# Sign, bias and second layer re-dealt between the engines of an embedding-bag MLP on eight cores

## The chip, the cores and the metric

The kernel runs on one Trainium2 chip, the same program on all 8 cores, each on its own 256 of the 2048 input rows. The metric is the time on the device of the slowest core, in microseconds. The kernel before took 47.23 us, the median of three runs (46.99 to 47.34).

## The reference

Each input row is a bag of 100 word numbers. The reference marks the words that occur (once, however often they occur), and sends the row of zeros and ones through two linear layers:

```python
bipr = jnp.zeros((b, n + 1), jnp.float32)
bipr = bipr.at[jnp.arange(b)[:, None], x].set(1.0)
bipr = bipr[:, :-1]
h = bipr @ W1.T + b1          # 5000 words -> 256
return h @ W2.T + b2          # 256 -> 625
```

Everything is float32. Nothing is applied between the layers.

## The kernel before, in words

The 256 rows of a core are two tiles of 128. The vocabulary is 40 slices (KT) of 128 words.

**Counting.** VectorE turns the word numbers into one-hot codes (`make_codes`, L266). TensorE multiplies them, one small matmul for each input row (`count`, L347), into PSUM. 24 rows are a group, so a tile has five groups of 24 rows and one of 8: groups 0 to 5 are tile 0, groups 6 to 11 are tile 1, and group 11 is a short one. The sign of a count is the 0 or 1 that the layer needs. It is written to `hits` by ScalarE (`sign`, L188, a row of the profile at L192), and for the groups listed in `SIGN_DVE` by VectorE (L284, at L288). Before the change that is group 9 alone.

**First layer.** W1 comes from memory in 11 chunks (0 and 1 of two slices, 2 to 10 of four). Each is split into a high part by ScalarE (`split_high`, L186) and a low part by VectorE (`split_low`, L292). One matmul of 512 columns applies both parts of a slice (`first_layer`, L382, profile line L385); the first chunks of tile 0 are done in halves of 256 columns (`high_layer` L372, `low_layer` L379). TensorE's order is written out by hand from L405 to L439: ahead of tile 1's first layer, `wait_signs(1)` waits for all signs of tile 1; then come `first_layer(1, 0)`, `first_layer(1, 1)`, `low_layer(0, 2)` and `first_layer(1, 2)`, and from there the chunks alternate between the tiles up to chunk 7. Last come tile 0's chunks 8, 9, 10, then tile 1's 8, tile 0's two transposes, and tile 1's 9 and 10.

**Between the layers.** When a tile's first layer is done, ScalarE copies the high sums out of PSUM (`copy_high`, L197), VectorE adds the low sums in two halves (`add_low`, L300), TensorE transposes the two halves (L394), and ScalarE adds b1 to both (`add_b1`, L203), which is `ht_sb`. A single semaphore, `ht_ready`, counts these adds, and the second layer waits for both halves.

**Second layer.** `PIECES` cuts the 625 output columns of a tile: 300 and 325 for tile 0, 295, 165 and 165 for tile 1. A piece is two products of 128 (the halves c = 0 and c = 1), which the profile lists as four matmuls (`second_layer`, L396, profile line L401). VectorE adds b2 (`add_b2`, L303, profile line L307) and SP stores the piece (L172). SP issues every DMA of the kernel, in the order of the code; the loads of chunks 8, 9 and 10 wait until `split_low` of chunks 0, 1 and 2 has freed their slots (L164).

Each engine works through its own list in order: ScalarE ends with copy_high(0), add_b1(0), copy_high(1), add_b1(1), and VectorE with add_low(0), add_low(1), and the five `add_b2`.

Of the kernel before, what the change touches and what calls it, by code (L numbers as in the profile page):

```python
# [5 lines left out]
P = 128  # L6
# [6 lines left out]
def bag_mlp_kernel(nc: bass.Bass, x_t: bass.AP, w1_lanes: bass.AP, b1: bass.AP, w2_t: bass.AP, b2: bass.AP,  # L13
# [9 lines left out]
    ALU = mybir.AluOpType  # L23
# [3 lines left out]
    KT, D = w1_lanes.shape[1:]  # L27
# [25 lines left out]
    BUFS = 3  # L53

    CODED = [[(0, 3 * GR), (3 * GR, P)], [(0, 2 * GR), (2 * GR, P)]]
    CUTS = [[0, 300, C], [0, 295, 460, C]]
    PIECES = [(t, cuts[i], cuts[i + 1]) for t, cuts in enumerate(CUTS) for i in range(len(cuts) - 1)]


    SIGN_DVE = [2 * GROUPS - 3]  # L60
    W_FIRST = 4

    ctx = ExitStack()
    with ctx:
# [3 lines left out]
        def sem(name):  # L68
            return ctx.enter_context(nc.semaphore(name))
# [36 lines left out]
        high_copied = sem("high_copied")  # L106
        h_ready = sem("h_ready")
        ht_done = sem("ht_done")
        ht_ready = sem("ht_ready")
        y_done = sem("y_done")  # L110
        y_ready = sem("y_ready")
        stored = sem("stored")
# [32 lines left out]
        def ht_bank(t, c):  # L145
            return counts[:, 2 * t, c, 0:P]
# [35 lines left out]
        @block.scalar  # L182
        def _(act):
            def split_high(c):
                act.wait_ge(w_landed[c], 16)
                nc.scalar.activation(high_of(c), landed_of(c), ACT.Copy).then_inc(high_made, 1)  # L186

            def sign(n):  # L188

                act.wait_ge(counted, n + 1)  # L190
                src, dst = group_of(n)
                nc.scalar.activation(dst, src, ACT.Sign).then_inc(signed, 1)  # L192

            def copy_high(t):

                act.wait_ge(first_done, t + 1)
                nc.scalar.activation(h_sb[:, t, :], h_ps[:, t, 0:D], ACT.Copy).then_inc(high_copied, 1)  # L197

            def add_b1(t):
                act.wait_ge(b1_landed, 16)  # L200
                for c in range(DC):
                    act.wait_ge(ht_done, DC * t + c + 1)
                    nc.scalar.activation(ht_sb[:, t, c, :], ht_bank(t, c), ACT.Identity,  # L203
                                         bias=b1_sb[:, c:c + 1]).then_inc(ht_ready, 1)

            split_high(0)
            split_high(1)
            for n in range(GROUPS):
                sign(n)
            split_high(2)  # L210
            for n in range(GROUPS, 2 * GROUPS):
                if n not in SIGN_DVE:
                    sign(n)
            for c in range(3, NCH):
                split_high(c)
            copy_high(0)
            add_b1(0)
            copy_high(1)
            add_b1(1)

        @block.vector
        def _(dve):
# [72 lines left out]
            def add_low(t):  # L295

                dve.wait_ge(high_copied, t + 1)
                for c in range(DC):
                    half = h_sb[:, t, c * P:(c + 1) * P]
                    nc.vector.tensor_tensor(half, h_ps[:, t, D + c * P:D + (c + 1) * P], half,  # L300
                                            ALU.add).then_inc(h_ready, 1)

            def add_b2(n):  # L303
                t, first, last = PIECES[n]
                dve.wait_ge(b2_landed, 16)
                dve.wait_ge(y_done, n + 1)
                nc.vector.tensor_tensor(y_sb[:, t, first:last], y_bank(n), b2_sb[:, first:last],  # L307
                                        ALU.add).then_inc(y_ready, 1)
# [19 lines left out]
            for c in range(2, NCH):  # L328
                split_low(c)
            add_low(0)  # L330
            add_low(1)
            for n in range(len(PIECES)):
                add_b2(n)

        @block.tensor
        def _(pe):
            def keep_warm(n, halves=0):

                for _ in range(n):
                    nc.tensor.matmul(h_ps[:, 1, 0:D], ident[:, :],  # L340
                                     ident[:, :].unsqueeze(1).broadcast_to([P, D // P, P]), start=True, stop=True)
                for _ in range(halves):
                    nc.tensor.matmul(h_ps[:, 1, 0:P], ident[:, :], ident[:, :], start=True, stop=True)

            LAST = NCH - 3

            def count(n):  # L347
                t, g = divmod(n, GROUPS)

                end = min((g + 1) * GR, P)  # L350
                pe.wait_ge(coded, len(CODED[0]) * t + 1 + sum(r1 < end for _, r1 in CODED[t]))
                if n >= BUFS:

                    assert n - BUFS < min(SIGN_DVE)
                    pe.wait_ge(signed, n - BUFS + 1)
                for r in range(end - g * GR):
                    row, at = g * GR + r, r % BR * KT
                    last = nc.tensor.matmul(counts[:, n % BUFS, r // BR, at:at + KT], codes8[0:M, row, 0:P],  # L358
                                            codes8[0:M, row, P:P + KT], start=True, stop=True)
                last.then_inc(counted, 1)  # L360

            def wait_signs(t):
                by_dve = sum(n < (t + 1) * GROUPS for n in SIGN_DVE)
                pe.wait_ge(signed, (t + 1) * GROUPS - by_dve)
                if by_dve:
                    pe.wait_ge(signed_dve, by_dve)

            def high_layer(t, c):

                wait_high(pe, c)  # L370
                for k in range(CUT[c], CUT[c + 1]):
                    nc.tensor.matmul(h_ps[:, t, 0:D], hits[:, t, k, :], w1_parts[:, k, 0, :],  # L372
                                     start=(k == 0), stop=False, skip_group_check=True)

            def low_layer(t, c):

                pe.wait_ge(low_made, c + 1)
                for k in range(CUT[c], CUT[c + 1]):
                    nc.tensor.matmul(h_ps[:, t, D:2 * D], hits[:, t, k, :], w1_parts[:, k, 1, :],  # L379
                                     start=False, stop=False, skip_group_check=True)  # L380

            def first_layer(t, c):  # L382
                pe.wait_ge(low_made, c + 1)
                for k in range(CUT[c], CUT[c + 1]):
                    last = nc.tensor.matmul(h_ps[:, t, :], hits[:, t, k, :],  # L385
                                            w1_parts[:, k, :, :].rearrange("p a d -> p (a d)"),
                                            start=(k == 0), stop=(k == KT - 1), skip_group_check=True)
                if c == NCH - 1:
                    last.then_inc(first_done, 1)

            def transposes(t):
                for c in range(DC):
                    pe.wait_ge(h_ready, DC * t + c + 1)
                    nc.tensor.transpose(ht_bank(t, c), h_sb[:, t, c * P:(c + 1) * P], ident[:, :]).then_inc(ht_done, 1)  # L394

            def second_layer(n):  # L396
                t, first, last = PIECES[n]
                pe.wait_ge(w2_landed, 16)
                pe.wait_ge(ht_ready, DC * (t + 1))
                for c in range(DC):  # L400
                    mm = nc.tensor.matmul(y_bank(n), ht_sb[:, t, c, :], w2_sb[:, c, first:last],  # L401
                                          start=(c == 0), stop=(c == DC - 1))
                mm.then_inc(y_done, 1)

            pe.wait_ge(ident_made, 2)  # L405
            keep_warm(9, 1)
            for n in range(3):
                count(n)
            keep_warm(1)
            for n in range(3, GROUPS):  # L410
                count(n)
            keep_warm(1)
            count(GROUPS)
            count(GROUPS + 1)
            wait_signs(0)
            for c in range(3):
                high_layer(0, c)
            for n in range(GROUPS + 2, 2 * GROUPS):
                count(n)
            low_layer(0, 0)  # L420
            low_layer(0, 1)
            wait_signs(1)
            first_layer(1, 0)
            first_layer(1, 1)
            low_layer(0, 2)
            first_layer(1, 2)
            for c in range(3, LAST):
                first_layer(0, c)
                first_layer(1, c)
            for c in range(LAST, NCH):  # L430
                first_layer(0, c)
            first_layer(1, LAST)
            transposes(0)
            for c in range(LAST + 1, NCH):
                first_layer(1, c)
            second_layer(0)
            transposes(1)
            for n in range(1, len(PIECES)):
                second_layer(n)  # L439


# [28 lines left out]
```

## Time and profile before

| | |
|---|---|
| median of three runs | 47.23 us (46.99 to 47.34) |
| the profiled execution | 47.12 us |
| its span on the slowest core (7), first to last instruction | 45.3 us |
| spans of the eight cores | 44.7 to 45.3 us |
| TensorE busy | 37.9 us (84%) |
| VectorE busy | 28.3 us (62%) |
| ScalarE busy | 22.2 us (49%) |
| moved by DMA | 7.00 MB, of it 0.64 MB written |

The span is 1.8 us less than the time of that execution; what lies around it is not in the trace. The page has the chain of work that ended last: read from the bottom, each piece of it was released by the one above. Its last piece is an instruction of an engine, so the store behind it, which ends the kernel, has to be read from the DMA issues. In the timeline, a row is a start, a duration, the instruction, how many were merged, and in brackets how long its engine had been idle and what ended that. Consecutive matmuls overlap in the records: each is listed for about 0.4 us while the next one starts 0.23 us later.

### The profile page before, as it was taken

The page shows a single profiled execution, that of the slowest core. Times are in us where ns is not written, and L with a number is a line of the kernel's source. Part 1 is how long each engine was busy: PE and PEld are TensorE (multiplying, and loading weights), DVE is VectorE, ACT ScalarE, POOL GpSimd, SP SyncE. Part 2 cuts the span into 40 slices and gives each one's busy share as a digit, 9 for nine tenths or more (in the row PEclk, how much of TensorE's full clock was granted, in tenths as well). Part 3 has the DMA queues.
Part 4 walks back from the last instruction along what each step waited for, and adds up shares of the span by engine and source line. Part 5 has one row for each costly group of instructions (what it writes and reads, how often), then busy time and mean ns, then how long its engine had stood idle before and what let it go on. Part 6 is the DMA issues. An engine that isn't in the chain of part 4 may idle for free.

```text
span 45.3 us, 958 instructions; the slowest of 8 cores (44.7 to 45.3 us)
## 1 busy us (share of the span) xinstructions
PE 37.9 (84%) x392; PEld 31.2 (69%) x392; DVE 28.3 (62%) x66; ACT 22.2 (49%) x29; POOL 0.7 (2%) x6
## 2 busy tenths in 40 slices
PE   0699995699999999699999999999999999991000
PEld 0578883695959998488888888888867867790000
DVE  0029999999999969959999790982021044463000
ACT  3700503199999999999945809710035035000000
POOL 3200000000000000000000000000000000000000
PEclk9999999999999999999999999999999999999999
DMA  0289979710027899899999989840000000335300
GB/s 0 65 186 253 136 195 325 242 76 14 0 29 163 220 278 343 264 293 271 235 351 293 235 294 338 317 176 22 0 0 0 0 0 0 136 122 191 117 0 0
DMA packets 2978, 7.00 MB, mean 154 GB/s; under 512 B 442, under 2 KB 1182, under 8 KB 2974
## 3 DMA queue, kind: packets, MB, share of 16 engines
q1 hardware_dynamic: 2974, 6.95, 53.8%
q8 instruction: 3, 0.05, 0.4%
q14 instruction: 1, 0.01, 0.1%
HBM read 6.31 MB, written 0.64 MB: 153 GB/s over the span
## 4 chain that ended last, share of the span: by engine, by line
PE 59%; DVE 22%; DMA 5%; ACT 3%; issue 1%; DVEq 0%
PE h_ps L385 37%; DVE codes L277 12%; PE counts L401 8%; PE counts L358 7%; DMA x_sb<-x_t 5%; DVE planes L261 4%; ACT hits L192 3%; PE h_ps L372 3%; PE counts L394 2%; PE h_ps L401 1%; PE h_ps L379 1%; DVE index L234 1%; DVE wrap L240 1%; DVE place L256 1%; DVE y_sb L307 1%
## 5 line engine op out<-in xcount | busy, mean ns | idle before, releaser
L385 PE MATMUL h_ps<-w_parts,hits 128*128 128x512 f32 x72 | 17.1, 393 | 0.4 <-ACT hits L192 0.4
L385 PEld LDWEIGHTS h_ps<-w_parts,hits 128*128 128x128 f32 x72 | 13.4, 189 | 3.2 <-ACT hits L192 0.6
L186 ACT ACTIVATE w_parts<-w_raw 128x1024 fp32r<-128x1024 f32 (+1 forms) x11 | 10.5, 986 | 7.7 <-DMA w_raw<-w_lanes 7.7
L292 DVE TENSOR_TENSOR w_parts<-w_raw,w_parts 128x1024 fp32r<-128x1024 f32 (+1 forms) x11 | 12.0, 1126 | 2.3 <-ACT w_parts L186 2.3
L192 ACT ACTIVATE hits<-counts 128x960 fp32r<-128x960 f32 (+1 forms) x11 | 8.8, 893 | 1.1 <-PE counts L358 1.0
L358 PEld LDWEIGHTS counts<-codes 100*128 100x128 fp8e4 x256 | 6.8, 95 | 2.3 <-DVE codes L277 2.1
L340 PE MATMUL h_ps<-ident 128*128 128x256 f32 x22 | 7.0, 473 | 1.5 <-POOL ident L179 1.5
L358 PE MATMUL counts<-codes 100*128 100x40 fp8e4 x256 | 7.3, 179 | 1.2 <-DVE codes L277 0.9
L277 DVE TENSOR_SCALAR codes<-planes 100x288 int32<-100x288 int32 (+6 forms) x32 | 8.1, 336 | 0.0
L340 PEld LDWEIGHTS h_ps<-ident 128*128 128x128 f32 x22 | 5.0, 241 | 2.4 <-POOL ident L179 1.5
L300 DVE TENSOR_TENSOR h_sb<-h_ps,h_sb 128x128 f32<-128x128 f32 x4 | 1.0, 286 | 5.5 <-ACT h_sb L197 5.5
L401 PE MATMUL counts<-w_sb,ht_sb 128*128 128x300 f32 (+3 forms) x16 | 4.0, 392 | 0.0
L401 PEld LDWEIGHTS counts<-w_sb,ht_sb 128*128 128x128 f32 x16 | 2.8, 189 | 0.8
L197 ACT ACTIVATE h_sb<-h_ps 128x256 f32<-128x256 f32 x2 | 0.8, 386 | 5.0 <-PE h_ps L385 5.0
L307 DVE TENSOR_TENSOR y_sb<-counts,b_sb 128x300 f32<-128x300 f32 (+3 forms) x4 | 1.8, 441 | 1.7 <-PE counts L401 1.6
L261 DVE TENSOR_TENSOR planes<-one,place 100x432 int32<-100x432 int32 (+3 forms) x4 | 2.1, 554 | 0.0
L203 ACT ACTIVATE ht_sb<-counts,b_sb 128x128 f32<-128x128 f32 x4 | 1.3, 366 | 1.6 <-PE counts L394 1.6
L233 DVE TENSOR_SCALAR wrap<-x_sb 100x256 int32<-100x256 int32 x1 | 0.3, 294 | 2.2 <-DMA x_sb<-x_t 2.2
L186 ACT ACT_TABLE_LOAD x1 | 1.3, 1283 | 0.7 <-PEq L463 0.7
L288 DVE TENSOR_SCALAR hits<-counts 128x960 fp32r<-128x960 f32 x1 | 1.2, 1158 | 0.4 <-PE counts L358 0.4
L379 PE MATMUL h_ps<-w_parts,hits 128*128 128x256 f32 x8 | 1.4, 291 | 0.0
L372 PE MATMUL h_ps<-w_parts,hits 128*128 128x256 f32 x8 | 1.3, 304 | 0.0
(23 smaller groups left out, 9.6 us busy)
## 6 DMA issues: line engine op xcount, KB each, us to landing
w_raw<-w_lanes SPq DMA_DIRECT2D x9, 512.0 KB, 7.8
w_sb<-w_t SPq DMA_DIRECT2D x1, 625.0 KB, 10.8
w_raw<-w_lanes SPq DMA_DIRECT2D x2, 256.0 KB, 4.7
b_sb<-b SPq DMA_DIRECT2D x1, 312.5 KB, 10.7
y<-y_sb SPq DMA_DIRECT2D x2, 82.5 KB, 3.3
y<-y_sb SPq DMA_DIRECT2D x1, 162.5 KB, 2.2
y<-y_sb SPq DMA_DIRECT2D x1, 150.0 KB, 2.3
y<-y_sb SPq DMA_DIRECT2D x1, 147.5 KB, 2.7
```

What stands on the lines that cost most here:

```text
L186: nc.scalar.activation(high_of(c), landed_of(c), ACT.Copy).then_inc(high_made, 1)
L192: nc.scalar.activation(dst, src, ACT.Sign).then_inc(signed, 1)
L261: return step(nc.vector.tensor_tensor(planes[0:M, t, :, r0:r1, :], one[0:M, :].unsqueeze(2).unsqueeze(3).broadcast_to([M, PAIRS, r1 - r0, 2]),
L277: last = nc.vector.tensor_scalar(codes[0:M, r0:r1, :].rearrange("m r (j b i) -> m b r j i", b=BITS, i=2)[:, b, :, 0:used, :], planes[0:M, ...
L292: nc.vector.tensor_tensor(low_of(c), landed_of(c), high_of(c).bitcast(fp32), ALU.subtract).then_inc(low_made, 1)
L307: nc.vector.tensor_tensor(y_sb[:, t, first:last], y_bank(n), b2_sb[:, first:last], ALU.add).then_inc(y_ready, 1)
L340: nc.tensor.matmul(h_ps[:, 1, 0:D], ident[:, :], ident[:, :].unsqueeze(1).broadcast_to([P, D // P, P]), start=True, stop=True)
L358: last = nc.tensor.matmul(counts[:, n % BUFS, r // BR, at:at + KT], codes8[0:M, row, 0:P], codes8[0:M, row, P:P + KT], start=True, stop=True)
L372: nc.tensor.matmul(h_ps[:, t, 0:D], hits[:, t, k, :], w1_parts[:, k, 0, :], start=(k == 0), stop=False, skip_group_check=True)
L379: nc.tensor.matmul(h_ps[:, t, D:2 * D], hits[:, t, k, :], w1_parts[:, k, 1, :], start=False, stop=False, skip_group_check=True)
L385: last = nc.tensor.matmul(h_ps[:, t, :], hits[:, t, k, :], w1_parts[:, k, :, :].rearrange("p a d -> p (a d)"), start=(k == 0), stop=(k == ...
L401: mm = nc.tensor.matmul(y_bank(n), ht_sb[:, t, c, :], w2_sb[:, c, first:last], start=(c == 0), stop=(c == DC - 1))
```

## The change

`SIGN_DVE` becomes groups 9 and 11, so VectorE also signs the short group 11. Tile 1's output is cut in two pieces (340 and 285 columns) where there were three. `ht_ready` becomes two semaphores, one for each half; ScalarE adds b1 to half 0 and VectorE to half 1. The order of TensorE's tail changes: tile 0's transposes go into the middle of tile 1's chunk 9, tile 0's first piece into the middle of chunk 10, and tile 0's second piece is done in parts around tile 1's transposes. VectorE adds b2 to piece 0 ahead of `add_low(1)`. W1's loads, the counting, and the amount of matmul columns stay as they are.

```diff
-    CUTS = [[0, 300, C], [0, 295, 460, C]]
+    CUTS = [[0, 300, C], [0, 340, C]]
-    SIGN_DVE = [2 * GROUPS - 3]
+    SIGN_DVE = [2 * GROUPS - 3, 2 * GROUPS - 1]
-        ht_ready = sem("ht_ready")
+        ht_ready = [sem(f"ht_ready{c}") for c in range(DC)]
...
             def add_b1(t):                                   # ScalarE
                 act.wait_ge(b1_landed, 16)
-                for c in range(DC):
-                    act.wait_ge(ht_done, DC * t + c + 1)
-                    nc.scalar.activation(ht_sb[:, t, c, :], ht_bank(t, c), ACT.Identity,
-                                         bias=b1_sb[:, c:c + 1]).then_inc(ht_ready, 1)
+                act.wait_ge(ht_done, DC * t + 1)
+                nc.scalar.activation(ht_sb[:, t, 0, :], ht_bank(t, 0), ACT.Identity,
+                                     bias=b1_sb[:, 0:1]).then_inc(ht_ready[0], 1)
...
+            def add_b1(t):                                   # VectorE
+                dve.wait_ge(b1_landed, 16)
+                dve.wait_ge(ht_done, DC * t + DC)
+                nc.vector.tensor_scalar(ht_sb[:, t, 1, :], ht_bank(t, 1), b1_sb[:, 1:2], None,
+                                        ALU.add).then_inc(ht_ready[1], 1)
...
             add_low(0)
+            add_b1(0)
+            add_b2(0)
             add_low(1)
-            for n in range(len(PIECES)):
+            add_b1(1)
+            for n in range(1, len(PIECES)):
                 add_b2(n)
...
-            def first_layer(t, c):
+            def first_layer(t, c, part=slice(None)):
                 pe.wait_ge(low_made, c + 1)
-                for k in range(CUT[c], CUT[c + 1]):
+                for k in range(CUT[c], CUT[c + 1])[part]:
...
+            def half_piece(n, c, a=0, b=None):
+                t, first, last = PIECES[n]
+                b = last - first if b is None else b
+                pe.wait_ge(w2_landed, 16)
+                pe.wait_ge(ht_ready[c], t + 1)
+                mm = nc.tensor.matmul(y_bank(n)[:, a:b], ht_sb[:, t, c, :], w2_sb[:, c, first + a:first + b],
+                                      start=(c == 0), stop=(c == DC - 1), skip_group_check=True)
+                if c == DC - 1 and b == last - first:
+                    mm.then_inc(y_done, 1)
...
             first_layer(1, LAST)
-            transposes(0)
-            for c in range(LAST + 1, NCH):
-                first_layer(1, c)
+            first_layer(1, LAST + 1, slice(0, CHUNK // 2))
+            transpose(0, 0)
+            transpose(0, 1)
+            first_layer(1, LAST + 1, slice(CHUNK // 2, CHUNK))
+            first_layer(1, LAST + 2, slice(0, CHUNK // 2))
             second_layer(0)
-            transposes(1)
-            for n in range(1, len(PIECES)):
+            first_layer(1, LAST + 2, slice(CHUNK // 2, CHUNK))
+            half_piece(1, 0)
+            half_piece(1, 1, 0, 160)
+            transpose(1, 0)
+            half_piece(1, 1, 160)
+            transpose(1, 1)
+            for n in range(2, len(PIECES)):
                 second_layer(n)
```

## Rows read from the trace of the kernel before

**Rows 1.** The head of the profile's page: the span.

```profile
span 45.3 us, 958 instructions; the slowest of 8 cores (44.7 to 45.3 us)
```

**Rows 2.** The chain that ended last, in order of time: start us, us, what.

```profile
20.57 13.61 PE h_ps L385 x60
...
34.17 0.42 PE counts L394 x2
34.59 1.86 PE h_ps L385 x8
36.45 1.01 PE counts L401 x4
37.46 0.32 PE counts L394 x2
37.78 2.65 PE counts L401 x12
40.44 0.57 PE h_ps L401 x4
...
41.10 0.33 DVE y_sb L307
```

**Rows 3.** The DMA issues, stores only, each window apart: size, us to landing.

```profile
y<-y_sb SPq DMA_DIRECT2D x1, 162.5 KB, 2.2
...
y<-y_sb SPq DMA_DIRECT2D x1, 147.5 KB, 2.7
...
y<-y_sb SPq DMA_DIRECT2D x1, 82.5 KB, 3.5
```

**Rows 4.** The timeline of SP, issues of the second, third and last store.

```profile
39.52 0.34 SPq L172 DMA_DIRECT2D y<-y_sb  x1
...
40.48 0.33 SPq L172 DMA_DIRECT2D y<-y_sb  x1
...
41.46 0.33 SPq L172 DMA_DIRECT2D y<-y_sb  x1
```

**Rows 5.** The timeline of ScalarE and TensorE where tile 1's first layer begins.

```profile
17.52 0.97 ACT L192 ACTIVATE hits<-counts 128x960 fp32r<-128x960 f32 x1
...
18.39 0.43 ACT L192 ACTIVATE hits<-counts 128x320 fp32r<-128x320 f32 x1
...
18.88 0.50 PE L385 MATMUL h_ps<-w_parts,hits 128*128 128x512 f32 x1 [0.36 <-ACT hits L192]
```

**Rows 6.** Groups by line and shape: busy us, mean ns of one, idle before.

```profile
L385 PE MATMUL h_ps<-w_parts,hits 128*128 128x512 f32 x72 | 17.1, 393 | 0.4 <-ACT hits L192 0.4
...
L288 DVE TENSOR_SCALAR hits<-counts 128x960 fp32r<-128x960 f32 x1 | 1.2, 1158 | 0.4 <-PE counts L358 0.4
...
L307 DVE TENSOR_TENSOR y_sb<-counts,b_sb 128x325 f32<-128x325 f32 x1 | 0.5, 498 | 0.9 <-PE counts L401 0.9
...
L307 DVE TENSOR_TENSOR y_sb<-counts,b_sb 128x165 f32<-128x165 f32 x1 | 0.3, 331 | 0.1
```

**Rows 7.** The timeline of VectorE and TensorE around chunk 2 of W1.

```profile
16.90 1.16 DVE L288 TENSOR_SCALAR hits<-counts 128x960 fp32r<-128x960 f32 x1 [0.36 <-PE counts L358]
...
17.98 1.21 DVE L292 TENSOR_TENSOR w_parts<-w_raw,w_parts 128x1024 fp32r<-128x1024 f32 x1
...
19.92 0.28 PE L379 MATMUL h_ps<-w_parts,hits 128*128 128x256 f32 x1
```

**Rows 8.** The timeline of VectorE: the last chunk's low part.

```profile
29.71 1.23 DVE L292 TENSOR_TENSOR w_parts<-w_raw,w_parts 128x1024 fp32r<-128x1024 f32 x1 [0.20 <-ACT w_parts L186]
```

**Rows 9.** The timeline between tile 1's two layers.

```profile
36.29 0.92 PE L401 MATMUL counts<-w_sb,ht_sb 128*128 128x300 f32 x3
...
36.49 0.39 ACT L197 ACTIVATE h_sb<-h_ps 128x256 f32<-128x256 f32 x1 [1.36 <-PE h_ps L385]
36.91 0.29 DVE L300 TENSOR_TENSOR h_sb<-h_ps,h_sb 128x128 f32<-128x128 f32 x1 [2.70 <-ACT h_sb L197]
...
37.30 0.48 PE L394 MATMUL counts<-ident,h_sb 128*128 128x128 f32 x2
...
37.68 0.37 ACT L203 ACTIVATE ht_sb<-counts,b_sb 128x128 f32<-128x128 f32 x1 [0.81 <-PE counts L394]
```

More of the change, by code:

```diff
@@ L387, in first_layer, with transpose, second_layer @@
                                             start=(k == 0), stop=(k == KT - 1), skip_group_check=True)
-                if c == NCH - 1:
+                if k == KT - 1:
                     last.then_inc(first_done, 1)
-            def transposes(t):
-                for c in range(DC):
[L393 to L403, printed above, removed]
+            def transpose(t, c):
+                pe.wait_ge(h_ready, DC * t + c + 1)
+                nc.tensor.transpose(ht_bank(t, c), h_sb[:, t, c * P:(c + 1) * P], ident[:, :]).then_inc(ht_done, 1)
+            def half_piece(n, c, a=0, b=None):
[7 more added lines that the diff above has]
+                    mm.then_inc(y_done, 1)
+            def second_layer(n):
+                for c in range(DC):
+                    half_piece(n, c)
             pe.wait_ge(ident_made, 2)
```

## The prediction

> **What bounds the kernel now.** The page's head gives the span to be explained, 45.3 us [rows 1]. The execution took 47.12 us, so 1.8 us lie around the span and are carried along unchanged. The sum below is against 47.12 us. The median of the runs is 47.23, 0.11 above it, and that is added at the end.
>
> The view to read first is the chain of waits in order of time [rows 2]. From 20.57 us it is TensorE alone, one matmul of 512 columns every 0.227 us (13.61 / 60), until the last add of b2 at 41.10. So whatever makes TensorE's long stretch begin earlier moves everything behind it, and each stall in its tail is paid in full. A wait before 20.57 counts too if it is TensorE's: the idle 0.36 us at 18.88 is such a one [rows 5].
>
> The chain stops at an instruction, and the store behind it must be read elsewhere. The last store is issued at 41.46 [rows 4] and lands 3.5 us later [rows 3], at about 44.95; the span ends 0.4 us after that. So three limits follow one another: the handover at 18.8, TensorE's tail from 34.17 to 41.01, and 3.5 us of store. The change touches all three.
>
> The stores are what I look at longest. The second, 162.5 KB issued at 39.52, lands after 2.2 us, at 41.7. The third, 147.5 KB issued at 40.48, lands after 2.7, at 43.2. The last, only 82.5 KB, takes 3.5 [rows 3, 4]. A smaller store takes longer because it comes behind others: they pile up. Behind the second landing, the remaining 312.5 KB in three stores need 44.95 - 41.7 = 3.2 us.
>
> **Part 1: VectorE signs group 11.** Now ScalarE ends group 10's sign at 18.49 and group 11's at 18.82, and TensorE starts at 18.88 [rows 5]. Without the second sign ScalarE is ready 0.33 us earlier. VectorE's sign of 320 elements is not in the trace; its price is bounded by the sign of 960 (1158 ns) and the add of 325 columns (498 ns), and the two adds give a slope, (498 - 331) / 160 = 1.04 ns per column [rows 6], so 1158 - 640 x 1.04 = 0.49 us. It takes the place where `split_low(2)` starts now, 17.98 [rows 7], and ends at 18.47. Both engines are done at about 18.49, and TensorE gains 0.33 there.
>
> Most of that doesn't last. `split_low(2)` is queued behind the new sign and comes 0.41 us later (0.49 less the 0.08 by which VectorE's instructions overlap: 16.90 + 1.16 against 17.98). It ends at 17.98 + 0.41 + 1.21 = 19.60. TensorE needs it for `low_layer(0, 2)`, now at 19.92 and then at 19.59. After the end of what it waits for, TensorE's weight load needs 0.05 us (18.82 to 18.88), and a matmul right behind a late load is 0.11 longer than its like (0.50 against 393 ns, [rows 5, 6]). So that matmul really runs from 19.60 + 0.16 = 19.76: of the 0.33 us **0.16 stay**. The bounds are 0.33, if the stall is hidden, and 0, if VectorE's new sign starts 0.2 us late and the handover waits for it.
>
> The later `split_low(2)` also makes SP issue chunk 10's load and the loads of b1, W2 and b2 0.4 us later. I cost that at nothing. Chunk 10's low part starts at 29.71 and is done at 30.94 [rows 8], while tile 0's matmuls of that chunk are the eighth to fifth before the transposes, so they start near 34.0 - 8 x 0.227 = 32.2: 1.2 us of cover, of which the 0.16 takes a little. If it were gone, the price is what the load is later by, at most 0.4.
>
> **Part 2: TensorE's tail.** The matmul columns are the same. Twelve matmuls for 785 columns take 2.65 us [rows 2], 3.38 ns per column of a whole piece; a half costs half. The split of piece 1 adds two listed matmuls and the missing third cut takes four away, worth 0.01 together. What moves is the stalls:
> - Tile 0's transposes now take 0.42 against tile 1's 0.32 [rows 2], because they wait for `add_low(0)`. With two matmuls more in front (0.45) the wait is covered: -0.10.
> - Tile 1's way to its first transpose. The first layer's matmuls leave room for the next one at 36.29, and the transpose starts at 37.30: 1.01 us, made of ScalarE's copy, VectorE's add and their waits [rows 9]. Now piece 0 covers it exactly. Then piece 0 is already done, and the cover is half 0 of piece 1 (325 columns, 0.55) and 160 columns of half 1 (0.27 to 0.28): 0.83. **+0.18**.
> - From the transpose to `ht_ready`. The transpose starts at 37.30, ScalarE's add runs from 37.68 to 38.05 [rows 9], and with 0.16 for the late load as above, the next matmul can run 0.91 after the transpose. Now 325 columns (1.1 us) cover it. Then it is the rest of piece 1 (165 columns of one half, 0.28) and two transposes (0.32): 0.60. **+0.31**.
> - VectorE's add of b1 to half 1 isn't in the trace. By its nearest row, the add of 128 columns that takes 0.29 [rows 9], it is ready 0.44 + 0.38 + 0.29 = 1.11 after the first transpose, while half 0 of piece 2 keeps TensorE until 0.91 + 0.57. Hidden, by 0.15 after the load's lead of 0.23; up to 0.1 if it takes as long as ScalarE's 0.37 and starts late. `add_b2(0)`, ahead of `add_low(1)` on VectorE, ends about 0.3 us before ScalarE's copy does and delays nothing.
>
> TensorE's stream ends 0.38 us later by this (-0.10 + 0.18 + 0.31 - 0.01). The last add of b2 has 285 columns and takes 331 + 120 x 1.04 = 456 ns: +0.12. With the 0.16 of part 1 the last store is issued at 41.46 + 0.38 + 0.12 - 0.16 = **41.80, 0.34 later than now**.
>
> **Part 3: four stores for five.** Carried through in the same way, piece 0's store is issued near 37.3 and is gone before the others. The second (162.5 KB) goes out at 39.64: VectorE must first add b1. The third (170 KB) follows at 40.9, the last (142.5 KB) at 41.80. I see two ways to read its landing off the rows.
> - The nearest row in size and distance is the present third store: 147.5 KB, 0.96 us behind one of 162.5 KB, landing after 2.7 [rows 3, 4]. Then the end is 41.80 + 2.7 = 44.5, which is 0.45 earlier than now.
> - The distances of landings. From the second to the third now 1.45 us (147.5 KB in one store), from the third to the last 1.76 (165 KB in two). A price for each store and each KB that fits both is 0.16 and 0.0088. Then 170 KB take 1.65 and 142.5 KB 1.41, and behind a second landing at 41.8 the end is 44.86: 0.09 earlier.
>
> I take the middle, 0.27 earlier, because the new third store is larger and a little closer than its model: 47.12 - 0.27 = 46.85, and with the 0.11 to the median 46.96. I lean a little to the first reading, the one that rests on a store as it was, and say **46.9 us**.
>
> **The rivals.**
> - **Case A, the forecast** (46.7 to 47.15, chance 0.48): as above.
> - **Case B, the pile dissolves** (0.20). The last store takes 2.2 as the second does, which had a free queue ahead: 41.80 + 2.2 = 44.0, 0.95 earlier, 46.3; or 2.5 and more of the handover's gain, 46.5. For it: the slow landings are those of the two small stores in quick succession. Against it: the third store, with room ahead, already takes 2.7.
> - **Case C, bytes alone set the end** (0.17). Behind the second landing there are 312.5 KB before (147.5 + 82.5 + 82.5) and after (170 + 142.5). If only they count, the end moves with the second store, 0.12 later: 47.35. For it: the fixed share per store is small in the second reading. Against it: 162.5 KB landed in 2.2 us, and the last two small stores took 1.76 for 165 KB.
> - **Case D, slower** (0.15). The place is the last store. If its 3.5 us come from being the last one while all cores write, and not from its size or from its forerunners, they stay, and the 0.34 us by which it is issued later are paid in full: 47.6; with none of part 1's gain 47.7 to 47.8. It decides from a landing over 3.15 us. Against it: landings grow in steps from store to store, 2.2, 2.7, 3.5.
>
> The Trainium skill, "DMA: Bandwidth & Descriptors", section "Anatomy of one DMA — SWDGE (gpsimd) path", has a rule that speaks for D: a DMA costs about 2.0 us whatever its size and bytes / 436 GB/s on top. By it the last store would go from 2.2 to 2.3 us and the change would cost 0.34 + 0.14, giving 47.7. The row of 3.5 us for 82.5 KB is not what that formula gives. The same page, section "Latency and other measured facts", says that the fixed part is smaller where the memory is less loaded, which speaks for A and B.
>
> **How the numbers follow.** A difference under 1%, 0.47 us, is about what a measurement of this kernel can't tell from none; the borders are 46.76 and 47.70. Faster by more: all of B and a third of A, 0.20 + 0.16 = 0.36. Slower by more: most of D, 0.12. Within: the rest, 0.52. The range goes from 46.35 (B's bulk) to 47.6 (D's middle) and leaves out about 0.05 below and 0.10 above. It holds the unknown costs: 0 to 0.33 at the handover, up to 0.1 for VectorE's add.
>
> **What would show it.** TensorE's first 512-column matmul starts at 18.55, then the low matmuls of chunk 2 wait for VectorE. The page shows idle time at tile 1's transposes (0.2) and at piece 2's first weights (0.3, released by ScalarE's add of b1), and none at tile 0's transposes. SP's last issue stands at 41.8 and lands in 2.6 to 3.0 us. The prediction is wrong if TensorE has no idle time in the tail, if the last issue is before 41.5, or if the last landing still takes 3.3 or more.

## The result, and the profile after

The changed kernel takes 46.83 us (median of 20 runs, 46.36 to 47.30), the kernel before 47.37 us (median of 20, 46.99 to 47.63). The ratio is 0.9886, with an interval of 0.9864 to 0.9908: 1.1% or 0.54 us faster. The forecast was 46.9 us. The page after, its head and its stores:

```profile
span 44.9 us, 957 instructions; the slowest of 8 cores (44.3 to 44.9 us)
...
L410 PE MATMUL counts<-w_sb,ht_sb 128*128 128x300 f32 (+5 forms) x18 | 4.9, 401 | 0.2 <-ACT ht_sb L202 0.2
L410 PEld LDWEIGHTS counts<-w_sb,ht_sb 128*128 128x128 f32 x18 | 3.2, 188 | 1.4 <-issue 0.4
...
y<-y_sb SPq DMA_DIRECT2D x1, 170.0 KB, 2.1
y<-y_sb SPq DMA_DIRECT2D x1, 162.5 KB, 2.2
y<-y_sb SPq DMA_DIRECT2D x1, 150.0 KB, 1.9
y<-y_sb SPq DMA_DIRECT2D x1, 142.5 KB, 2.7
```

The span is 0.4 us shorter than [rows 1]. The last store has 142.5 KB instead of 82.5 and lands after 2.7 us instead of 3.5 [rows 3]. On this core that is the whole gain, for TensorE and VectorE end later than before, as the chain in order of time shows (start us, us, what):

```profile
20.43 14.09 PE h_ps L394 x62
34.52 0.22 PE counts L402 x2
34.74 0.93 PE h_ps L394 x4
35.67 1.01 PE counts L410 x4
36.68 0.45 PE h_ps L394 x2
37.13 0.82 PE counts L410 x4
37.95 0.32 PE counts L402
38.27 0.02 issue
38.30 0.02 ACTq L201
38.31 0.05 issue
38.36 0.38 ACT ht_sb L202
38.73 0.14 issue
38.87 2.35 PE counts L410 x8
...
41.32 0.46 DVE y_sb L313
```

Where the chain of before was TensorE without a break [rows 2], it now leaves TensorE at 38.27, goes through ScalarE's add of b1, and comes back at 38.87. The last add starts at 41.32 instead of 41.10. The store goes out at 41.80 (timeline of SP):

```profile
39.55 0.34 SPq L172 DMA_DIRECT2D y<-y_sb  x1
...
40.90 0.33 SPq L172 DMA_DIRECT2D y<-y_sb  x1
...
41.80 0.33 SPq L172 DMA_DIRECT2D y<-y_sb  x1
```

The early parts drift against each other: the sign of group 9 on VectorE (16.90 in [rows 7]) starts anywhere from 16.6 to 17.3 us on the cores of these kernels. So in what follows, issue times are also counted from the start of that sign, as a mean over the eight cores of one execution. The landing column is the mean time from the last issue to its landing. Each kernel is compared with runs of the kernel before on the same chip; those medians were 47.27 us for e1 to e4, 46.85 for e5 to e8, and 46.84 for e9 and e10. The ratios leave out the slower executions that every kernel has now and then, so they are not quite the quotients of the medians.

| kernel | last issue | lands after | ratio (interval) |
|---|---|---|---|
| before | 24.53 | 3.21 | 1 |
| changed | 24.92 | 2.38 | 0.9886 (0.9864 to 0.9908) |
| e1 sign of group 11 alone | 24.40 | 3.20 | 0.9984 (0.9955 to 1.0014) |
| e2 340 and 285 columns alone | 24.65 | 2.76 | 0.9879 (0.9843 to 0.9915) |
| e3 both of these | 24.52 | | 0.9853 (0.9811 to 0.9895) |
| e4 changed, piece 0 as cover | 24.31 | 2.55 | 0.9789 (0.9752 to 0.9825) |
| e5 last two pieces in one store | 24.54 | 2.18 | 0.9854 (0.9809 to 0.9899) |
| e8 changed, with three pieces | 24.76 | 2.85 | 1.0021 (0.9989 to 1.0053) |
| e9 e4 with e5's store | 24.21 | 2.21 | 0.9773 (0.9739 to 0.9808) |
| e10 e2, last store in two | 25.03 | 2.71 | 1.0120 (1.0070 to 1.0169) |

Mean issue times repeat to about 0.02 us where the kernels are alike, and the cores of one execution lie within 0.06 us of each other. The exception is core 7 of the changed kernel, which issues at 25.20 where the other seven do at 24.85 to 24.89; without it the mean is 24.88. Its TensorE had to wait for the last chunk of W1 (weight load, and the VectorE instruction that released it):

```profile
32.27 0.19 PEld L394 LDWEIGHTS h_ps<-w_parts,hits 128*128 128x128 f32 x1 [0.46 <-DVE w_parts L291]
...
31.00 1.22 DVE L291 TENSOR_TENSOR w_parts<-w_raw,w_parts 128x1024 fp32r<-128x1024 f32 x1 [0.53 <-ACT w_parts L186]
```

On the other seven cores that instruction ends between 30.2 and 31.2 and TensorE doesn't wait.

Landings repeat less well: issue and landing together give the changes from before that the ratios give only within 0.6 us (e10: 0.0 in the trace, +0.56 timed; e5: -1.0 and -0.7). Where they differ the ratio decides. In e3's profiled execution two cores land after 3.1 us and six after 2.1 to 2.4, so its mean is left out.

### The profile page after: what moved, and what is told of

Same layout as the page of the kernel before. It is cut to its first block, busy times and chain, and to the rows that moved or that the text cites. A ratio compares the mean times of both kernels' runs of the same rounds, so it can differ in the third digit from the quotient of the medians.

```text
span 44.9 us, 957 instructions; the slowest of 8 cores (44.3 to 44.9 us)
## 1 busy us (share of the span) xinstructions
PE 39.0 (87%) x390; PEld 31.5 (70%) x390; DVE 29.1 (65%) x68; ACT 21.5 (48%) x26; POOL 0.7 (2%) x6
## 4 chain that ended last, share of the span: by engine, by line
PE 61%; DVE 23%; DMA 5%; issue 2%; ACT 1%; DVEq 0%; ACTq 0%
PE h_ps L394 37%; DVE codes L276 12%; PE counts L410 9%; PE counts L367 8%; DMA x_sb<-x_t 5%; DVE planes L260 4%; PE h_ps L388 3%; PE h_ps L381 3%; PE counts L402 1%; DVE y_sb L313 1%; DVE index L233 1%; DVE wrap L239 1%; ACT ht_sb L202 1%; DVE place L255 1%; DVE wrap L232 1%
## 5 line engine op out<-in xcount | busy, mean ns | idle before, releaser
L349 PE MATMUL h_ps<-ident 128*128 128x256 f32 x22 | 7.9, 520 | 1.5 <-POOL ident L179 1.5
L349 PEld LDWEIGHTS h_ps<-ident 128*128 128x128 f32 x22 | 5.6, 268 | 2.6 <-POOL ident L179 1.5
L410 PE MATMUL counts<-w_sb,ht_sb 128*128 128x300 f32 (+5 forms) x18 | 4.9, 401 | 0.2 <-ACT ht_sb L202 0.2
L287 DVE TENSOR_SCALAR hits<-counts 128x960 fp32r<-128x960 f32 (+1 forms) x2 | 1.6, 824 | 0.4 <-PE counts L367 0.4
L202 ACT ACTIVATE ht_sb<-counts,b_sb 128x128 f32<-128x128 f32 x2 | 0.7, 367 | 2.0 <-PE counts L402 2.0
L306 DVE TENSOR_SCALAR ht_sb<-counts,b_sb 128x128 f32<-128x128 f32 x2 | 0.7, 351 | 1.5 <-PE counts L402 1.5
L388 PE MATMUL h_ps<-w_parts,hits 128*128 128x256 f32 x8 | 1.5, 304 | 0.0
## 6 DMA issues: line engine op xcount, KB each, us to landing
y<-y_sb SPq DMA_DIRECT2D x1, 142.5 KB, 2.7
```

What stands on the lines that cost most here:

```text
L287: nc.vector.tensor_scalar(dst, src, 0.0, None, ALU.is_gt).then_inc(signed_dve, 1)
L349: nc.tensor.matmul(h_ps[:, 1, 0:D], ident[:, :], ident[:, :].unsqueeze(1).broadcast_to([P, D // P, P]), start=True, stop=True)
L410: mm = nc.tensor.matmul(y_bank(n)[:, a:b], ht_sb[:, t, c, :], w2_sb[:, c, first + a:first + b], start=(c == 0), stop=(c == DC - 1), skip_g ...
```

## The experiments

The theory (theory 1 in the expectations): the gain is the stores' alone (fewer, larger, further apart), half of the gain at the handover is lost again to `split_low(2)`, and the new tail of TensorE costs time. Its rivals are in the expectations.

**e1, the sign of group 11 alone**

```diff
-    SIGN_DVE = [2 * GROUPS - 3]
+    SIGN_DVE = [2 * GROUPS - 3, 2 * GROUPS - 1]
```

> The kernel before with one part of the change: VectorE signs groups 9 and 11. Theory 1 (a later split_low(2) takes back half of the handover's gain): TensorE's first 512-column matmul starts 0.28 to 0.33 us earlier, the last store is issued 0.16 us earlier, at 41.3 on a core where it now goes at 41.46, and the ratio is 0.9966. Rival (the gain is kept whole): 0.33 us, ratio 0.993. Rival (it is lost behind split_low or the loads): ratio 1.000. The last landing should stay at 2.9 to 3.5 us, since the stores' sizes and distances are as they were.

The last issue comes 0.13 us earlier (24.53 to 24.40), close to the 0.16 expected. The ratio can't tell 0.9966 from 1; it does exclude 0.993, the whole 0.33 us. In the changed kernel the mechanism can be read from the timeline (TensorE's matmuls and weight loads, VectorE):

```profile
18.60 0.47 PE L394 MATMUL h_ps<-w_parts,hits 128*128 128x512 f32 x1
...
18.01 0.49 DVE L287 TENSOR_SCALAR hits<-counts 128x320 fp32r<-128x320 f32 x1
...
18.42 1.22 DVE L291 TENSOR_TENSOR w_parts<-w_raw,w_parts 128x1024 fp32r<-128x1024 f32 x1
...
19.69 0.19 PEld L388 LDWEIGHTS h_ps<-w_parts,hits 128*128 128x128 f32 x1 [0.36 <-DVE w_parts L291]
```

The first wide matmul starts at 18.60, 0.28 earlier than in [rows 5] (0.30 on the mean of the cores, counted from the sign of group 9). VectorE's sign takes 0.49 us, `split_low(2)` starts at 18.42 instead of 17.98, and the weight load of `low_layer(0, 2)` has to wait for its end at 19.64: the row ends with the engine it waited for.

**e2, tile 1 in 340 and 285 columns alone**

```diff
-    CUTS = [[0, 300, C], [0, 295, 460, C]]
+    CUTS = [[0, 300, C], [0, 340, C]]
```

> The kernel before with tile 1's output in 340 and 285 columns instead of 295, 165 and 165. TensorE's tail is as before and the last add is 0.12 us longer, so the last store is issued 0.11 us later, near 41.57. Theory 1 (two small stores in quick succession are what lands late): the last store lands after 2.4 to 2.7 us instead of 2.9 to 3.5, the end is 0.5 to 0.65 us earlier, ratio 0.986 to 0.990. Rival (bytes alone set the end): ratio 0.998 to 1.003. Rival (the last store takes over 3 us whatever its size): ratio 1.002 to 1.005.

The last issue is 0.12 us later, and yet the ratio is 0.9879. This one line gives what the whole change gives (0.9886). Both rivals would have put it at 0.998 or above.

**e3, e1 and e2 together** (both diffs, TensorE's tail as before)

> The kernel before with the sign of group 11 on VectorE and tile 1 in 340 and 285 columns, but the order of TensorE's tail and b1 on ScalarE as before. Theory 1 (the new tail costs 0.39 us of TensorE's time and gives nothing back): the last store is issued at 41.4 and lands after 2.4 to 2.7, so the kernel is 0.3 to 0.4 us faster than the changed one, ratio 0.980 to 0.983. Rival (piece 0 stored 0.8 us earlier is what thins out the stores): the last landing stays at 2.8 or more and the ratio is 0.988 or higher, like the changed kernel's 0.9886 or worse.

The last issue is at 24.52, 0.36 us ahead of the seven cores of the changed kernel that go together (24.88), so the new tail costs TensorE 0.36 us, close to the 0.39 of the forecast. e8 against e1, the same step with three pieces, gives 0.36 too (24.76 and 24.40). The time is less clear: 0.9853 lies between theory 1's 0.980 to 0.983 and the rival's 0.988, and its interval touches both. e4 and e8 decide.

**e4, piece 0 as cover.** The changed kernel with its tail partly undone:

```diff
-            first_layer(1, LAST + 2, slice(0, CHUNK // 2))
+            first_layer(1, LAST + 2)
             second_layer(0)
-            first_layer(1, LAST + 2, slice(CHUNK // 2, CHUNK))
-            half_piece(1, 0)
-            half_piece(1, 1, 0, 160)
             transpose(1, 0)
-            half_piece(1, 1, 160)
             transpose(1, 1)
-            for n in range(2, len(PIECES)):
+            for n in range(1, len(PIECES)):
...
             add_b1(0)
-            add_b2(0)
             add_low(1)
+            add_b2(0)
             add_b1(1)
```

> The changed kernel with one part of its tail undone: piece 0 again runs after all of tile 1's chunk 10, directly ahead of both transposes of tile 1, and piece 1 whole behind them; VectorE adds b2 to piece 0 between add_low(1) and its add of b1. Tile 0's transposes stay in the middle of chunk 9. Theory 1: the two stalls of 0.18 and 0.31 us vanish, tile 0's transposes stay covered (0.1), the last store is issued near 41.3 and the kernel is 0.4 to 0.5 us faster than the changed one, ratio 0.978 to 0.981. Rival (the stores set the end): the last landing grows by what the issue gains, ratio 0.987 to 0.990.

0.9789, as theory 1 had it. Its interval lies wholly below the changed kernel's. The chain of e4:

```profile
20.69 14.11 PE h_ps L394 x62
34.80 0.22 PE counts L402 x2
35.02 1.39 PE h_ps L394 x6
36.41 1.01 PE counts L410 x4
37.41 0.32 PE counts L402 x2
37.73 3.22 PE counts L410 x12
...
41.05 0.46 DVE y_sb L313
```

The chain stays on TensorE to the end: the transposes are followed by matmuls at once, and ScalarE's add no longer appears. What remains of the new tail is its good part, tile 0's transposes inside chunk 9, at 0.22 us instead of 0.42 [rows 2]. The last issue is 0.61 us earlier than in the changed kernel (0.57 without core 7). The landing is 0.17 longer (2.55 for 2.38), which leaves 0.44; timed it is 0.46 (0.97%). Beside e3, which has the old tail, e4's last issue is 0.21 earlier, and that is the 0.20 of tile 0's transposes. So b1's second half on VectorE, which no run has by itself, shows no gain of its own here.

**e5, the last two pieces in one store.** The kernel before; only the list of stores changes:

```diff
-            for n, (t, first, last) in enumerate(PIECES):
-                sp.wait_ge(y_ready, n + 1)
+            STORES = [(1, PIECES[0]), (2, PIECES[1]), (3, PIECES[2]), (5, (1, 295, C))]
+            for n, (t, first, last) in STORES:
+                sp.wait_ge(y_ready, n)
...
-            sp.wait_ge(stored, 16 * len(PIECES))
+            sp.wait_ge(stored, 16 * len(STORES))
```

> The kernel before, with nothing changed on the compute engines; only the last two pieces (82.5 KB each) are stored by one DMA of 165 KB, issued when the last one is ready. The last issue stays where it is (41.4 on the mean of the cores), the bytes are the same, and the first 82.5 KB go out 0.56 us later than before. Theory 1 (two small stores in quick succession land late, 3.2 us on the mean): one store lands after 2.4 to 2.8, 0.4 to 0.7 us earlier, ratio 0.985 to 0.992. Rival (bytes alone, as they come): it can only be later than before, ratio 1.000 to 1.010. Rival (the last store takes over 3 us whatever its size): ratio 0.998 to 1.003.

0.9854, with the compute engines untouched and the last issue at the same place (24.54). Holding back the first 82.5 KB by half a microsecond and sending them with the rest makes the kernel 0.7 us faster. No price per byte can do that. The store lands after 2.18 on the mean, sooner than the 2.4 to 2.8 that I expected. The page's stores, against 3.5 in [rows 3]:

```profile
y<-y_sb SPq DMA_DIRECT2D x1, 165.0 KB, 2.2
y<-y_sb SPq DMA_DIRECT2D x1, 162.5 KB, 2.2
y<-y_sb SPq DMA_DIRECT2D x1, 150.0 KB, 2.1
y<-y_sb SPq DMA_DIRECT2D x1, 147.5 KB, 2.2
```

**e6 and e7, the last store alone.** In both, SP waits for the last `y_ready` and issues that one store; all other stores are left out, on every core, and with them most of the output. e6 is the kernel before, e7 is e4; each ran once.

> The kernel before without its first four stores: only the last piece (82.5 KB) is written, so most of the output is left out. Theory 1 (it waits behind the others): it lands 1.7 to 2.1 us after its issue instead of 3.2 on the mean of the cores. Rival (the last store takes over 3 us because all cores end together): 2.9 or more.

> The kernel with piece 0 as cover (340 and 285 columns) without its first three stores: only the last piece (142.5 KB) is written. With e6 it gives the price of bytes in a store that has nothing ahead. By bytes at the rate of one store's packets (150 KB in 0.63 us) 60 KB more are 0.25 us; if a store's price is mostly its number, the difference is under 0.15; if bytes at 0.0088 us per KB, 0.5.

The store on one core of each, first e6, then e7:

```profile
y<-y_sb SPq DMA_DIRECT2D x1, 82.5 KB, 2.0
```

```profile
y<-y_sb SPq DMA_DIRECT2D x1, 142.5 KB, 1.9
```

The mean over the cores is 1.98 us (1.6 to 2.4) for 82.5 KB and 1.90 (1.8 to 2.1) for 142.5 KB. So a store with nothing ahead takes 2 us, its size doesn't show in that ("under 0.15" of the expectation came), and being the last one on eight cores doesn't either. The 1.2 us that the last small store takes on top come from the stores ahead of it, whether those of its own core or those of the others: both were left out together.

The traces also tell where these 1.2 us lie, for they hold the packets of the DMA engines. The last two numbers of a stretch are the share of the DMA engines' time and the GB/s. Here are the kernel before (core 7, last store issued at 41.46 and landed at 44.95) and e6 (core 5, issued at 41.39 and landed at 43.76):

```profile
41.40:42.80 1.40, 0.00 (x0) 0.00 (x0) 0.04 (x1) 0.00 (x0) 0.00 (x0) 1.00 0.64 208
42.80:45.00 2.20, 0.00 (x0) 0.00 (x0) 0.00 (x0) 0.00 (x0) 0.00 (x0) 1.00 0.00 0
```

```profile
41.40:42.80 1.40, 0.00 (x0) 0.00 (x0) 0.00 (x0) 0.00 (x0) 0.00 (x0) 1.00 0.19 60
42.80:45.00 2.20, 0.00 (x0) 0.00 (x0) 0.00 (x0) 0.00 (x0) 0.00 (x0) 1.00 0.00 0
```

In both, the last packet is over by 42.8. As a mean over the cores, the last store's packets end this long after its issue, and the landing comes this much later still:

| kernel | last store, KB | issue to last packet | last packet to landing |
|---|---|---|---|
| e6, alone | 82.5 | 1.26 | 0.73 |
| before | 82.5 | 1.24 | 1.96 |
| e8 | 82.5 | 1.24 | 1.61 |
| e7, alone | 142.5 | 1.40 | 0.50 |
| changed | 142.5 | 1.38 | 1.00 |
| e2 | 142.5 | 1.38 | 1.38 |
| e5 | 165 | 1.44 | 0.73 |

The last store's packets don't queue: they are over just as soon with four stores ahead as with none, and those of the larger stores 0.14 to 0.2 us later. All that the stores ahead cost lies between the last packet and the landing.

**e8, the changed kernel with three pieces**

```diff
-    CUTS = [[0, 300, C], [0, 340, C]]
+    CUTS = [[0, 300, C], [0, 295, 460, C]]
```

> The changed kernel with one part undone: tile 1's output again in 295, 165 and 165 columns. TensorE's tail keeps its stalls, the last add is 0.12 us shorter, the last store is issued at 41.7. Theory 1 (the gain is the number of stores, the new tail loses): the last store takes 2.9 to 3.2 us again, the ratio to the kernel before is 1.002 to 1.006. Rival (piece 0's early store thins the pile): it takes 2.5, ratio 0.990.

With the old cuts the rest of the change gains nothing: 1.0021, the interval on both sides of 1. The landing of 2.85 is short of theory 1's 2.9 to 3.2 and well above the rival's 2.5. Its small stores:

```profile
y<-y_sb SPq DMA_DIRECT2D x2, 82.5 KB, 3.1
```

**e9, e4 with e5's store.** Tile 1 is computed in three pieces and stored in two.

> The kernel with piece 0 as cover (e4), with tile 1 computed in 295, 165 and 165 columns and the last two of these stored by one DMA of 165 KB, as in e5. The last add is 0.12 us shorter than with 285 columns, so the last store is issued at 41.2 on the mean of the cores. Theory 1 (a store lands after 2.0 when nothing is close ahead, after 2.2 behind one that is 1 us ahead): it lands after 2.2, ratio to the kernel before 0.974 to 0.978, a little better than e4's 0.979. Rival (the landing time comes back as the issue gets earlier): 2.5, ratio 0.981.

0.9773, as expected, with a landing of 2.21. That is the fastest kernel here, 45.74 us beside 46.84 of before. Its interval overlaps with e4's, so its lead over the changed kernel is shown and the one over e4 is not.

**e10, e2 with the last store split**

```diff
-            for n, (t, first, last) in enumerate(PIECES):
-                sp.wait_ge(y_ready, n + 1)
+            STORES = [(1, PIECES[0]), (2, PIECES[1]), (3, PIECES[2]), (4, (1, 340, 483)), (4, (1, 483, C))]
+            for n, (t, first, last) in STORES:
+                sp.wait_ge(y_ready, n)
...
```

> The kernel of e2 (before, with 340 and 285 columns), with the last 285 columns stored by two DMAs of 71 KB issued one right behind the other instead of one of 142.5 KB. The first of the two is issued when e2's last store was, the second 0.4 us later. If only the issue costs, the end is 0.4 us later than e2's 0.988: ratio 0.996. Theory 1 (small stores in quick succession land late by themselves): the last of them takes 2.9 to 3.2 instead of e2's 2.8 and the ratio is 0.998 to 1.006. If neither the number nor the size counts and the DMA engines just have the same bytes to write, the ratio stays at 0.988 to 0.991.

1.012, worse than any expectation: 2.4% behind e2, of which the later issue (25.03 for 24.65) explains 0.38 us, or 0.8%. The rows of the slowest core:

```profile
y<-y_sb SPq DMA_DIRECT2D x1, 71.5 KB, 2.4
y<-y_sb SPq DMA_DIRECT2D x1, 71.0 KB, 3.1
```

In the profiled execution, the mean over the cores is 2.71, no more than e2's 2.76, so this trace does not hold the rest of the loss that the timed runs show. The direction is settled (two small stores are worse than one), its size in this case isn't.

## Why the prediction was right, point by point

**What bounds the kernel.** Right for TensorE's tail and the last store: moving either moved the end (e4, e5). The handover moved the last issue by 0.13 us (e1), which is too little to show in the time of e1.

**Part 1.** VectorE's sign was predicted at 0.49 us and took 0.49. The handover gained 0.28 to 0.30 (for 0.33), and 0.13 stayed in e1 (for 0.16). The later loads, which I cost at nothing with 1.2 us of cover, cost nothing on seven cores: TensorE's wide matmuls run without a break in the chain from 20.43 to 34.52. On core 7 the cover was gone and TensorE lost 0.32 us, inside the "at most 0.4" that I gave for that case. The traces don't show that the change did this. Chunk 10's load was issued at 19.64 there as on the other cores and landed at 29.88 instead of by 28.8, and no core of any other kernel here waits so.

**Part 2.** The sum was right and its terms were not. Predicted were stalls of -0.10, +0.18 and +0.31, together +0.39. Measured are -0.20 and +0.56, together +0.36.
- Tile 0's transposes take 0.22 instead of 0.42: -0.20. The mis-sized term is the -0.10; I took tile 1's 0.32 as the time of two transposes that don't wait, and it has a wait in it.
- Tile 1's two transposes with their waits now take 0.88 (from 37.79, where a matmul could have followed the 160 columns, to 38.95, where piece 2 really gets going, less 0.28 for the 165 columns), against 0.32 of before: +0.56 for the predicted +0.49. Part of the excess is after ScalarE's add, which ends at 38.73 while the weight load starts at 38.84:

```profile
38.87 0.52 PE L410 MATMUL counts<-w_sb,ht_sb 128*128 128x340 f32 x1 [0.21 <-ACT ht_sb L202]
...
38.84 0.19 PEld L410 LDWEIGHTS counts<-w_sb,ht_sb 128*128 128x128 f32 x1 [0.45 <-issue]
...
38.36 0.37 ACT L202 ACTIVATE ht_sb<-counts,b_sb 128x128 f32<-128x128 f32 x1 [0.81 <-PE counts L402]
...
38.77 0.35 DVE L306 TENSOR_SCALAR ht_sb<-counts,b_sb 128x128 f32<-128x128 f32 x1 [0.70 <-PE counts L402]
```

That is 0.11 us where I had 0.05. The weight load's idle time is written as "issue" on its own row; that ScalarE ended it stands on the row of the matmul. VectorE's add of b1 took 0.35 us, not 0.29, and stayed hidden, since it ends at 39.12, and the weight load of half 1 starts at 39.24 and its matmul at 39.52.

Together the last issue was predicted 0.34 us later. It is 0.35 later on seven cores (0.39 with core 7), and at 41.80 on the slowest core, the very number of the sum. That it fits so well is partly luck: two stalls were mis-sized by 0.10 and 0.07 in opposite directions.

**Part 3.** The first of my two readings was right: 2.7 predicted and 2.7 on the slowest core, and on the mean of the cores the third store of before, its model, takes 2.43 and the changed kernel's last one 2.38. The second failed: a price of 0.0088 us for each KB. By it the 60 KB between e6 and e7 were worth 0.5 us; they measured -0.1. It took the distances between landings for the work of a queue that is never empty. But 0.96 of the 1.45 us between the second and third landing is the distance of their issues, and the last store's packets don't queue behind those ahead, as the table behind e7 shows. In e5, 165 KB land 1.03 us behind the store ahead on the mean, where this price gives 1.61. My mean of a right and a wrong reading gave 0.27 us of gain, 46.9, where the measured gain was 0.54. The first reading alone, 0.45, was nearer. So the gain was forecast at half of what it was, and it is luck that 46.83 stands so close to 46.9: the kernel before, 47.23 in the three runs that I had, has a median of 47.37 in the twenty beside the changed one.

**The rivals.** Case B (the pile dissolves) did not come with this change (2.38 on the mean), but its figure of 2.2 is what e5 and e9 reach. Case C (bytes alone) and case D (the last store stays at 3.5) are excluded by e5, e6 and e2. I held "within 1%" the likeliest, with 0.52 against 0.36 for faster; the change came out at 1.1% faster, just beyond that border, with an interval (0.9 to 1.4%) that has it inside.

**The rule of the page.** In the Trainium skill, "DMA: Bandwidth & Descriptors", section "Anatomy of one DMA — SWDGE (gpsimd) path", a DMA costs about 2.0 us whatever its size, and its bytes at 436 GB/s on top. The section is on DMAs that gpsimd issues; here SP issues them. An estimate by that page is 2.19 us for e6 and 2.33 for e7. They measured 1.98 and 1.90, so the trace agrees with the fixed part and shows nothing of the part for bytes in the landing. For a store behind others the estimate misses: 2.19 beside 3.21 us in the kernel before, and 2.39 beside 2.18 in e5. The loss that the prediction worked out by the page (47.7) did not come, and the measurement decides.

**What stays open.** Why close small stores land late. It isn't their packets, which are over 1.24 us after the issue with stores ahead and without; what the landing waits for after them, no trace here shows. e5 changes the stores' number, size and distance at once, and no run holds two of the three fixed. Whether an early piece 0 thins the stores is open too: the landings suggest it (2.38 for the changed kernel beside 2.76 in e2, and 2.85 in e8 beside 3.21 before), but landings scatter by this much, and the timed e3 does not settle it. At most it gives back part of what the new tail costs; e4 shows that taking piece 0 and half of piece 1 forward loses 0.46 us.

## What to carry to other kernels

When the last engine instruction isn't the end, read the stores one by one: issue, size, time to landing. The last store here was small and slow because of the stores ahead of it. Joining such a store with its neighbour can pay although the first bytes then leave later (0.7 us here). Before matmuls are moved forward to finish one piece early, ask what they were covering: piece 0 hid the 1.0 us between tile 1's layers, and putting it back there was worth 0.46 us.

## What the runs showed of the hardware that I had not expected

A store of 82.5 KB and one of 142.5 KB take the same 1.9 to 2.0 us when nothing is ahead (e6, e7). A small store's last packet is over 1.24 to 1.26 us after its issue whether four stores are ahead or none, and the landing follows after 1.96 or 0.73 us (before, e6). Five stores within 3.4 us take 2.0, 2.2, 2.4, 2.8 and 3.2 us in their order; with the last two joined the same bytes take 2.0, 2.1, 2.1 and 2.2 (means over the cores, before and e5). Two transposes of 128 by 128 inside a stream of matmuls take 0.22 us; the 0.42 and 0.32 of before both had waits in them.
